# Score weights from a transposed W1 on TensorE, and the projection in single steps

**Trace summary.** One profiled execution on the slowest core, in us unless ns is written; L12 is line 12 of the kernel. 1 busy time (PEld: TensorE's weight loads), 2 busy tenths in 40 slices (PEclk: granted clock), 3 DMA queues, 4 the chain that ended last, 5 costly groups with the idle time before them and its releaser, 6 DMA issues. The chain is left out here.

```text
span 1587.1 us, 23986 instructions
## 1 busy us (share of the span) xinstructions
PE 1277.6 (81%) x6922; PEld 1129.4 (71%) x6923; DVE 941.2 (59%) x1759; ACT 448.7 (28%) x795; POOL 620.8 (39%) x532
## 2 busy tenths in 40 slices
PE   2688889949998348788687999387889999999980
PEld 1244445649998347568687999387889999999980
DVE  8977778868884769554566444143444444444445
ACT  8555550046662048121011111011111111111110
POOL 4212110000000000480001766589888781665885
PEclk8599999979999759888899999699999999999995
DMA  7045550021000010583123985666766663554558
GB/s 257 1 170 224 206 196 0 1 87 33 33 0 1 3 67 1 183 288 136 66 90 133 399 312 190 236 225 211 217 214 228 214 217 116 181 178 155 182 160 316
DMA packets 102917, 243.21 MB, mean 153 GB/s; under 512 B 12827, under 2 KB 48147, under 8 KB 102100
## 3 DMA queue, kind: packets, MB, share of 16 engines
q1 hardware_dynamic: 57796, 104.20, 20.6%
q10 hardware_dynamic: 38672, 106.97, 18.6%
q0 software_dynamic: 6400, 31.46, 5.7%
HBM read 156.80 MB, written 85.78 MB: 153 GB/s over the span
## 5 line engine op out<-in xcount | busy, mean ns | idle before, releaser
L1289 POOL TENSOR_TENSOR w_lo<-raw,w_hi 128x768 fp32r<-128x768 f32 x162 | 298.9, 1845 | 178.7 <-PE banks L1447 97.0
L1447 PE MATMUL banks<-w_hi,x_hi 128*128 (+1 forms) x828 | 298.3, 360 | 50.7 <-POOL w_lo L1289 50.7
L1447 PE MATMUL banks<-w_lo,x_hi 128*128 (+1 forms) x828 | 285.1, 344 | 0.0
L1447 PE MATMUL banks<-w_hi,x_lo 128*128 (+1 forms) x828 | 284.8, 344 | 0.0
L1577 ACT CAST x_hi<-banks 128x384 fp32r<-128x384 f32 x140 | 67.1, 480 | 687.4 <-PE banks L1434 210.6
L728 PE MATMUL ps_o<-h,weights 128*128 x1200 | 189.5, 320 | 49.6 <-DVE weights L807 44.2
L728 PEld LDWEIGHTS ps_o<-h,weights 128*128 128x128 f32 x1200 | 185.0, 198 | 54.1 <-issue 54.1
L1447 PEld LDWEIGHTS banks<-w_hi,x_hi 128*128 128x128 f32 x828 | 162.4, 196 | 52.3 <-issue 52.3
L1447 PEld LDWEIGHTS banks<-w_lo,x_hi 128*128 128x128 f32 x828 | 162.5, 196 | 0.0
L1447 PEld LDWEIGHTS banks<-w_hi,x_lo 128*128 128x128 f32 x828 | 161.4, 195 | 0.0
L1243 POOL MEMSET inner<- 1x128 f32 x2 | 0.3, 198 | 402.7 <-POOLq L625 402.7
(11 more groups left out here) (224 smaller groups left out, 2030.5 us busy)
## 6 DMA issues: line engine op xcount, KB each, us to landing
list_dram<-h ACTq DMA_DIRECT2D x5, 4608.0 KB, 13.5
x_row<-list_dram ACTq DMA_DIRECT2D x52, 384.0 KB, 3.7
raw<-in_gWg SPq DMA_DIRECT2D x96, 192.0 KB, 2.6
raw<-in_gWu SPq DMA_DIRECT2D x96, 192.0 KB, 3.3
raw<-in_gWd SPq DMA_DIRECT2D x48, 384.0 KB, 3.2
y_dram<-y ACTq DMA_DIRECT2D x48, 384.0 KB, 2.9
y_dram<-h ACTq DMA_DIRECT2D x5, 1536.0 KB, 16.9
z_t<-shift_dram SPq DMA_DIRECT2D x6, 1280.0 KB, 6.4
```

Source lines behind the costliest of these rows:

```text
L1289: nc.gpsimd.tensor_tensor(w_lo[:, b, q * D:(q + 1) * D], r, hi.bitcast(F32), ALU.subtract).then_inc(piece_cut, 1)
L1447: last = nc.tensor.matmul(ps[:, 0:I], rows[b][:, k, :], piece(buffer, w, k, which * I, I), start=(k == 0 and m == 0), stop=(k == KD - 1 an ...
```

**Starting point.**

| | before |
|---|---|
| time, median of 3 runs (lowest, highest) | 1602.66 us (1594.0, 1603.06) |
| profiled execution: its time, its span | 1588.8 us, 1587.1 us |
| PE, DVE busy, whole span | 81%, 59% |
| first stage, from 60 to 240 us: PE, DVE busy per 20 us | 14.5 to 17.6 us, 12.0 to 18.4 us |
| the same from 20 to 60 us | 7.6 to 7.9 us, 19.6 to 19.7 us |
| first pair products start | 17.28 us |

**Reference program.**

```python
x_norm = layer_norm(layer_norm(x), norm_g, norm_b)
h = (x_norm @ W1).reshape(n, 4, 192)
s_src = (h * a_src1).sum(-1)
s_dst = (h * a_dst1).sum(-1)
...
e = leaky_relu(s_src[src] + s_dst[dst], 0.2)
```

**Modification.** The columns of a_src1 and a_dst1 are loaded as a block-wise column matrix by 16 small transfers. TensorE transposes the 36 blocks of W1 at the start, ScalarE evicts them in five turns to the space of the turned tiles, and behind group 0 TensorE multiplies them with the column matrix in 36 matmuls; ScalarE copies the result beside W1. ScalarE puts g and b on as scale and bias in six evictions per turned tile, so that GpSimd has no part in either. The projection starts with group 8, with a new tile every six or seven groups, and goes on with one block of the depth (two matmuls) per group for six groups instead of three matmuls for four.

```diff
-        a_rows = sb("a_rows", [P, 2, D])
+        a_cols = sb("a_cols", [P, KD, 2 * SCORES])
         z = [sb(f"z{b}", [P, D]) for b in range(2)]
         zg_t = [sb(f"zg_t{b}", [P, KD, P]) for b in range(2)]
-        product = [zg_t[b][:, :, :].rearrange("p k n -> p (k n)") for b in range(2)]
+        w1_t = z_t[:, 0:KD, :]
...
-        FIRST_TURN = 12
-        turn_slot = [FIRST_TURN + 13 * t // 2 for t in range(T)]
-        STAT_SLOTS = range(2, 7)
-        VAR_SLOT = 7
-        LAST_SLOT = turn_slot[T - 1] + 6
-        assert LAST_SLOT < GROUPS and 2 * KD <= FIRST_TURN + 2
+        FIRST_TURN = 8
+        turn_slot = [FIRST_TURN + 62 * t // (T - 1) for t in range(T)]
+        STAT_SLOTS = range(1, 6)
+        VAR_SLOT = 5
+        z_slot = [FIRST_TURN - 1] + [g - 2 for g in turn_slot[1:]]
+        TURNS = [range(8 * m, min(8 * m + 8, KD * KD)) for m in range(-(-KD * KD // 8))]
+        assert turn_slot[T - 1] + 8 < GROUPS
...
-                for which, source in enumerate(("a_src1", "a_dst1")):
-                    sp.dma_start(a_rows[:, which, :], a[source].partition_broadcast(P)).then_inc(a_in, 16)
                 for col, source in ((g_col, "norm_g"), (b_col, "norm_b")):
                     with nc.allow_non_contiguous_dma("a vector laid over the partitions"):
                         sp.dma_start(col[:, :], a[source].rearrange("(k p) -> p k", p=P)).then_inc(cols_in, 16)
+                sp.wait_ge(a_clear, 1)
+                for h in range(H1):
+                    for which, source in enumerate(("a_src1", "a_dst1")):
+                        at = h // 2 * SCORES + 2 * which + h % 2
+                        whole, half = (0, 1) if h % 2 == 0 else (2, 1)
+                        k = h // 2 * 3
+                        first = h * C1 if h % 2 == 0 else h * C1 + P // 2
+                        rows = slice(0, P // 2) if h % 2 == 0 else slice(P // 2, P)
+                        rest = h * C1 + P if h % 2 == 0 else h * C1
+                        with nc.allow_non_contiguous_dma("a vector laid over the partitions"):
+                            sp.dma_start(a_cols[:, k + whole, at:at + 1], a[source][first:first + P]
+                                         .rearrange("(p o) -> p o", o=1)).then_inc(a_in, 16)
+                            sp.dma_start(a_cols[rows, k + half, at:at + 1], a[source][rest:rest + P // 2]
+                                         .rearrange("(p o) -> p o", o=1)).then_inc(a_in, 16)
                 sp.dma_start(acc[:, :, :], a["x"][0:NP, :].rearrange("(t p) d -> p t d", p=P)).then_inc(x_in, 16)
...
+                nc.gpsimd.memset(a_cols[:, :, :], 0.0).then_inc(a_clear, 1)
...
-                pool.wait_ge(w1_in, 32)
-                pool.wait_ge(a_in, 32)
-                for q in range(2 * KD):
-                    k, which = q // 2, q % 2
-                    if q >= 2:
-                        pool.wait_ge(scores_summed, q - 1)
-                    nc.gpsimd.tensor_tensor(product[q % 2].rearrange("p (n c) -> p n c", n=2),
-                                            w1[:, k, :, 0:HALF],
-                                            a_rows[:, which, :].rearrange("p (n c) -> p n c", n=2), ALU.mult)\
-                        .then_inc(products_made, 1)
-
-                def gain_and_shift(t):
-                    pool.wait_ge(turned_out, t + 1)
-                    if t == 0:
-                        pool.wait_ge(scores_summed, 2 * KD)
-                    if t >= 2:
-                        pool.wait_ge(h_ready, t - 1)
-                    for k in range(KD):
-                        last = nc.gpsimd.tensor_scalar(zg_t[t % 2][:, k, :], z_t[:, t, k * P:(k + 1) * P],
-                                                       g_col[:, k:k + 1], b_col[:, k:k + 1], ALU.mult, ALU.add)
-                    last.then_inc(zg_ready, 1)
-
...
-                def sum_scores(q):
-
-                    k, which = q // 2, q % 2
-                    act.wait_ge(products_made, q + 1)
-                    for h in range(H1):
-                        part = product[q % 2][:, h * C1:(h + 1) * C1]
-                        at = HALF + 2 * which + h % 2
-                        last = nc.scalar.activation(part, part, ACT.Copy, accum_out=w1[:, k, h // 2, at:at + 1])
-                    last.then_inc(scores_summed, 1)
+                spaces = (ps_p, ps_t)
+
+                for m, blocks in enumerate(TURNS):
+                    act.wait_ge(w1_turned, m + 1)
+                    for half in range(0, len(blocks), 4):
+                        c, k = blocks[half] // KD, blocks[half] % KD
+                        flat = w1_t.rearrange("p c n -> p (c n)")
+                        at = blocks[half] * P
+                        last = nc.scalar.copy(flat[:, at:at + 4 * P], spaces[m % 2][:, half // 4, 0:4 * P])
+                    last.then_inc(w1_t_out, 1)
 
                 act.wait_ge(lists_split, 1)
                 for g in range(LOOK):
...
                         if g >= HOTS:
                             act.wait_ge(pairs_ready, g - HOTS + 1)
                         last_pairs(hot_pair[g % HOTS], g)
-                    if slot < 2 * KD:
-                        sum_scores(slot)
+                    if slot == 1:
+                        act.wait_ge(scores_made, 1)
+                        nc.scalar.copy(w1[:, :, :, HALF:HALF + SCORES],
+                                       ps_p[:, 0, 0:2 * KD * SCORES].rearrange("p (k n s) -> p k n s", k=KD, n=2))\
+                            .then_inc(scores_out, 1)
...
                     if slot in turn_slot:
                         t = turn_slot.index(slot)
                         act.wait_ge(turned, t + 1)
+                        if t == 0:
+                            act.wait_ge(scores_made, 1)
+                            act.wait_ge(cols_in, 32)
+                        if t >= 2:
+                            act.wait_ge(h_ready, t - 1)
+                        for k in range(KD):
+                            last = nc.scalar.activation(zg_t[t % 2][:, k, :], ps_t[:, k // 4, (k % 4) * P:(k % 4 + 1) * P],
+                                                        ACT.Identity, bias=b_col[:, k:k + 1], scale=g_col[:, k:k + 1])
+                        last.then_inc(zg_ready, 1)
                         nc.scalar.copy(z_t[:, t, 0:4 * P], ps_t[:, 0, 0:4 * P])
                         nc.scalar.copy(z_t[:, t, 4 * P:D], ps_t[:, 1, 0:2 * P]).then_inc(turned_out, 1)
                         if t % 2 == 1:
...
-                    if slot - 6 in turn_slot:
-                        t = turn_slot.index(slot - 6)
+                    if slot - 8 in turn_slot:
+                        t = turn_slot.index(slot - 8)
                         act.wait_ge(h_ready, t + 1)
                         act.wait_ge(ones_set, 1)
...
+                spaces = (ps_p, ps_t)
+                pe.wait_ge(w1_in, 32)
+                for m, blocks in enumerate(TURNS):
+                    if m >= 2:
+                        pe.wait_ge(w1_t_out, m - 1)
+                    if m == 1:
+                        pe.wait_ge(bases_read, 1)
+                    for i, block in enumerate(blocks):
+                        c, k = block // KD, block % KD
+                        last = nc.tensor.transpose(spaces[m % 2][:, i // 4, (i % 4) * P:(i % 4 + 1) * P],
+                                                   w1[:, k, c // 3, (c % 3) * P:(c % 3 + 1) * P], ident[:, :])
+                    last.then_inc(w1_turned, 1)
+
+                def score_weights():
+                    pe.wait_ge(a_in, 16 * 4 * H1)
+                    pe.wait_ge(w1_t_out, len(TURNS))
+                    for k in range(KD):
+                        for c in range(KD):
+                            last = nc.tensor.matmul(ps_p[:, 0, k * 2 * SCORES:(k + 1) * 2 * SCORES],
+                                                    w1_t[:, c, k * P:(k + 1) * P], a_cols[:, c, :], start=(c == 0),
+                                                    stop=(c == KD - 1))
+                    last.then_inc(scores_made, 1)
+
...
+                    if g == 0:
+                        score_weights()
                     if g in turn_slot:
                         t = turn_slot.index(g)
-                        pe.wait_ge(bases_read, 1)
...
-                        part = g - turn_slot[t] - 2
-                        if not 0 <= part < 4:
+                        k = g - turn_slot[t] - 2
+                        if not 0 <= k < KD:
                             continue
-                        if part == 0:
-                            pe.wait_ge(scores_summed, 2 * KD)
+                        if k == 0:
+                            pe.wait_ge(scores_out, 1)
                             pe.wait_ge(zg_ready, t + 1)
                             if t >= 1:
                                 pe.wait_ge(h_out, t)
-                        for m in range(3 * part, 3 * part + 3):
-                            k, n = m // 2, m % 2
```

(38 more changed lines are left out.)

**Forecast.** TensorE was taken to mostly set the pace ahead of the first attention. Gains of 34 us (groups 12 to 70) and 2 us (last ten groups), minus 11 us at the start, gave 25 us less: 1577 us, range 1557 to 1598 us.

**Effect.** The kernel needs nearly the same time, 0.45% less.

| | before | after |
|---|---|---|
| time, median of 16 runs (lowest, highest) | 1599.62 us (1594.0, 1605.96) | 1592.87 us (1583.24, 1602.64) |
| ratio to before, 95% interval | | 0.9955 (0.9935 to 0.9975) |
| profiled execution: its time, its span | 1588.8 us, 1587.1 us | 1602.64 us, 1600.7 us |
| VectorE begins the next stage (profiled execution) | 240.37 us | 236.26 us |

The change gains about 7 us where 25 were forecast. The two profiled spans mislead: the execution profiled after is the slowest of its 16 runs, the one of before is faster than all of its 16. Read stage by stage, the changed stage ends 4.1 us earlier (236.26 against 240.37), and the execution is longer only behind it, in code that the change does not touch. So the two profiles are compared in the first stage alone, and the times by their medians.

What follows compares the result with a forecast made beforehand.

Steps and rivals of the forecast that it cites:

- The start: Ahead of group 12: turning W1 (9 us) and score matmuls (15 to 18 us) make group 12 some 11 us later, net.
- The pace: Groups 12 to 70: four TensorE instructions instead of six follow a group, 2.1 us instead of 2.69, 34 us less.
- The last ten groups: The end of the stage ahead of the first attention: 2 us less.
- the rival: Run with eviction moved ahead: ScalarE overloaded or low clock from TensorE's lighter load; tile 17 us or more, about 1590 us.
- The way to slower that was named: TensorE, waiting for VectorE, gets the low clock: 3.75 us per projection group, about 1627 us if half of 60 do.

**Why the forecast missed.**

**What the change brought, and its cause.** The kernel became 0.45% faster, about 7 us, where 25 us were forecast. The missing gain went into a wait that the change did not remove but gave another cause. Before, TensorE stood 26.5 us in ten places, one ahead of each tile's projection, nearly always until GpSimd had put g and b on. After, the projection in single steps ends only one or two groups of pairs ahead of the next tile's, and TensorE stands about 2.5 us in each of nine places (23.2 us in all) for ScalarE to evict the rows of the tile before, with its clock at the low level behind eight of them. With that eviction alone moved ahead of ScalarE's copies of the turned tile and its one-hots, the same kernel took 1562.33 us instead of 1592.87 us.

**The start: right in its price, too dark in its sum.** The score matmuls were put at 72 weight loads of 0.21 us, 15 us, rather 18 at the early clock; they took 15.15 us. Turning W1 took 6.3 us with its waits (11.17 to 17.47 us) instead of the 9 us forecast: the first eight transposes took 1.97 us, 0.25 us each as forecast, but from 14.50 us on eight took 1.04 us, 0.13 us each. The granted clock reads 1.00 for both, so it does not tell why. First pairs came at 19.85 us, not 25. The pairs of group 13 were 5.0 us late (67.88 against 62.87 us) instead of the 11 us forecast for group 12. Two later runs with the same start came to the turn of group 14 1.4 us earlier and 1.7 us later than this one, so the term is good to about 2 us.

**The pace: the step that failed.** The forecast took a group with projection at 0.84 + 4 x 0.30 = 2.04 us, level with VectorE, and 2.1 us for an average group, 34 us less over 58 groups. The first part holds: seamless groups repeat every 1.98 us. But the average from the turn of group 14 to that of group 70 was 2.54 us. The sum held only the cost of a group inside a tile and let all waits between tiles go; it left out that the six steps use up the groups in which the accumulators had been emptied. In the old order the pairs of three or four groups stood between one tile's last part and the next tile's first; with six steps there are one or two (two run in 1.52 us), while ScalarE first has g and b (2.20 us for a tile), the copies of the turned tile and the one-hots of a group to do. From group 13 to the turn of group 70 the change gained 154.8 - 145.1 = 9.7 us, not 34. The last ten groups, forecast 2 us shorter, became 0.6 us longer. The measured terms 5.0 - 9.7 + 0.6 make -4.1 us for the stage, which lies within the interval of the measured gain (4.0 to 10.4 us, 0.25% to 0.65% of 1599.62).

**What bears this out.** With only the old four parts of three matmuls put back, and score weights, g and b left as changed, the time was 1563.85 us, so the rest of the change is worth some 36 us by itself, and the steps, with the eviction where the change had put it, took 29 us of that away. Beside the rest of the change the steps bring nothing measurable: with the eviction moved ahead the kernel with steps took 1562.33 us, the same within the intervals, for a tile's twelve matmuls are only spread over six groups instead of four. With only the single steps put into the kernel before, TensorE waited for the eviction of the rows in five of ten places (10.2 us) instead of one (2.9 us), so this wait does not need ScalarE's new work; the waits for g and b shrank, and the steps gained 14 us there, so what a part is worth depends on what stands beside it. That ScalarE has too much to do in total was the rival, and it falls: with the same work in the other order, the eviction first, the waits went from 23.2 to 4.8 us.

**The way to slower that was named.** It was that TensorE, waiting for VectorE, would be granted the low clock in half of the groups. The low clock came, but of another wait and for less: from 113 to 117 us, behind one wait, the clock was 0.57, before it and after it 1.00. With idle transposes (of the identity, their result read by nothing) put into the wait the clock stayed at 1.00 behind it, and from the turn of group 14 to the next stage the kernel took 150.8 us instead of 165.7 us (135.3 us with the eviction moved ahead, where most of the wait is gone too); the time was 1580.64 us. TensorE hardly came to wait for VectorE at all: with the eviction moved ahead it was busy 120.23 us of the 125 from 75 to 200 us, at a clock of 1.00, and a group took 2.00 us (13.99/7), a little under the 2.1 forecast.

**What to carry to other kernels.**

Spreading an engine's work evenly can use up the gaps in which another engine empties its single accumulator: before spreading, find where the eviction ran and what stands ahead of it in the evicting engine's program, and put it ahead of work that nothing waits for. Removing the cause of a wait gives its time back only if the next thing waited for is ready earlier: here the eviction of the rows held TensorE in the place where g and b had. A wait of TensorE is priced with the slower instructions behind it, here some 15 us beside some 15 us of waiting. Add up a whole period (a tile) with its handovers, not only the steady step inside it.

**What was not expected of the hardware.**

A long stretch in which TensorE counts as busy all the time did not bring the clock back. The windows of the start after the change:

```profile
11.00:15.00 4.00, 3.83 (x21) 3.57 (x22) 3.93 (x20) 1.89 (x6) 0.00 (x0) 1.00 1.06 394
15.00:20.00 5.00, 2.33 (x18) 1.70 (x17) 2.05 (x10) 4.76 (x10) 0.00 (x0) 1.00 0.82 177
20.00:25.00 5.00, 5.00 (x27) 4.59 (x25) 2.06 (x8) 4.29 (x8) 0.00 (x0) 0.60 1.03 407
25.00:30.00 5.00, 5.00 (x25) 5.00 (x25) 0.00 (x0) 0.00 (x0) 0.00 (x0) 0.50 0.99 381
...
35.00:41.00 6.00, 6.00 (x21) 3.08 (x22) 3.67 (x12) 3.87 (x7) 0.00 (x0) 0.50 0.00 0
```

The clock reads 1.00 while W1 is turned and through the wait of 2.38 us that ends at 19.85 us. It falls in the first of the 72 instructions of 8 columns with a weight load of 128 x 128 each, whether by that wait or by these. But it then stays at 0.50, the 1.2 GHz level, for all of them and for most of the pairs behind, though PE is shown busy for 5.00 of 5 us; behind the wait at 112.96 us, with projection and pairs, it was back at 1.00 by 117 us. So busy time in the profile does not tell that the clock holds.

VectorE's four one-hots of a group took 2.35 us beside GpSimd's products in the kernel before (24.86 us), and 0.73 us where GpSimd was idle after the change. The Trainium skill, "SBUF — State Buffer", section "Who interferes with whom", says that VectorE's fast modes and GpSimd lock a port against each other; these two times agree with it, though no run here shows the port itself.
